# One of 72 gathers an image moved from GpSimd to SyncE, row by row

### Which function is being tuned?

```python
x = x + _L0_conv_ref(_gn(x), conv_w, conv_b)    # relu(xn^T xn)^2 times a linear map
x = x + _L1_conv_ref(_gn(x), ...)               # deformable 3x3 convolution
...
p = p_0 + p_n + offset + ad * p_n               # a position for each pixel and each of 9 taps
fx, fy = (jnp.floor(px), jnp.floor(py))
q_lt_x = jnp.clip(fx, 0, Hp - 1)
...
x_off = g_lt * gather(q_lt_x, q_lt_y) + g_rb * gather(q_rb_x, q_rb_y) \
      + g_lb * gather(q_lt_x, q_rb_y) + g_rt * gather(q_rb_x, q_lt_y)
x_off = x_off * mm
return conv2d(x_off, w_conv, None, ks, 0)
```

### What was edited?

The last gather of each image (group 17, fourth of the group) is no longer made by GpSimd. VectorE makes its 128 indices as one row of integers in one partition, after TensorE has turned the column of positions; SyncE loads them into registers, 16 at a time, and issues one transfer for each of 128 rows, two pieces of 1 KB each, into a buffer of its own. It does so in four quarters of 32 rows in the program for the same image: one before the store of the last image's second half, one before the input load, and two before the store of this image's first half, which the next table's writes follow. ScalarE waits for the four quarters before group 17.

```diff
+ROWS_AT_ONCE, LOADED = 32, 16
...
+        patch_rows = sb("patch_rows", [P, 4 * P])
+        idx_row = sb("idx_row", [1, P], U32)
...
+            def gather_rows(i, par, quarter):
+                if quarter == 0:
+                    sp.wait_ge(indices_ready, i + 1)
+                    sp.sem_inc(rows_admitted, 1)
+                    sp.wait_ge(table_ends, 16 * TABLE_ENDS)
+                    sp.wait_ge(table_written, TABLE_WRITES * (i + 1))
+                    sp.sem_inc(rows_admitted, 1)
+                    need(sp, partial_sums, 3 * GROUP * NG * i)
+                    sp.sem_inc(rows_admitted, 1)
+                for p0 in range(ROWS_AT_ONCE * quarter, ROWS_AT_ONCE * (quarter + 1), LOADED):
+                    _, rows = nc.values_load_multi_w_load_instructions(
+                        idx_row[0:1, p0:p0 + LOADED], engines=[mybir.EngineType.SP], min_val=0,
+                        max_val=FRONT + HP * WP, skip_runtime_bounds_check_because="positions are clipped")
+                    for p, row in enumerate(rows):
+                        sp.dma_start(patch_rows[p0 + p:p0 + p + 1, :].rearrange("p (a c) -> p a c", a=2),
+                                     tables[par][bass.ds(row, 2), :].unsqueeze(0)).then_inc(rows_gathered[quarter], 16)
...
             def body(i, par, stages, load):
+                if "C" in stages:
+                    gather_rows(i, par, 0)
                 if "D" in stages:
                     store(i - 1, 1)
+                if "C" in stages:
+                    gather_rows(i, par, 1)
                 if "A" in stages and load:
...
                 if "C" in stages:
+                    gather_rows(i, par, 2)
+                    gather_rows(i, par, 3)
                     store(i, 0)
...
                     for j in range(GROUP):
+                        if by_rows(g, j):
+                            continue
...
-                act.wait_ge(gathered[g % RING], 16 * GROUP * (NG // RING * i + g // RING + 1))
+                act.wait_ge(gathered[g % RING], 16 * gathers_until(i, g))
+                if g == NG - 1:
+                    for arrived in rows_gathered:
+                        act.wait_ge(arrived, 16 * ROWS_AT_ONCE * (i + 1))
...
+            def row_indices(m):
+                dve.wait_ge(indices_turned, m + 1)
+                for arrived in rows_gathered:
+                    need(dve, arrived, 16 * ROWS_AT_ONCE * m)
+                nc.vector.tensor_scalar(idx_row[:], small[0:1, 0:P], float(FRONT), None,
+                                        ALU.add).then_inc(indices_ready, 1)
...
+            def turn_indices(m, rows_before):
+                pe.wait_ge(b_vector, after(B_VECTOR, "flat", m))
+                pe.wait_ge(row_copied, rows_before)
+                nc.tensor.transpose(small[0:1, 0:P], flat[:, NT - 1, TAPS - 1:TAPS], ident[:]).then_inc(indices_turned, 1)
```

More of the change, by code:

```diff
@@ L188, in program @@
         gathered = [sem(f"gathered{r}") for r in range(RING)]
+        rows_gathered = [sem(f"rows_gathered{k}") for k in range(P // ROWS_AT_ONCE)]
+        rows_admitted = sem("rows_admitted")
+        indices_turned, indices_ready = sem("indices_turned"), sem("indices_ready")
         first_products = sem("first_products")
@@ L200, in program @@
         FILLS = 5
+        TABLE_ENDS, TABLE_WRITES = 8, 96
         predT = small[:, 16:16 + 2 * P].rearrange("p (s q k) -> p s q k", s=2, q=4)
@@ L205, in by_chunk, with by_rows, patches_of, gathers_until @@
             return t.rearrange("p (q s) k -> p s q k", s=2)
+        def by_rows(g, j):
+            return (g, j) == (NG - 1, GROUP - 1)
+        def patches_of(g, j):
+            return patch_rows[:] if by_rows(g, j) else patch[:, g % RING, j, :]
+        def gathers_until(i, g):
+            return (2 * GROUP - 1) * i + GROUP * (g // RING + 1) - 1 if g % RING == RING - 1 and g > RING else \
+                (2 * GROUP - (g % RING == RING - 1)) * i + GROUP * (g // RING + 1)
         def schedule(engine, start, body, tail):
@@ L281, in tail @@
                 sp.wait_ge(stats_admitted, 2 * B)
+                sp.wait_ge(rows_admitted, 3 * B)
                 sp.wait_ge(groups_admitted, NG * B)
@@ L298, in body @@
                         pool.wait_ge(b_vector, after(B_VECTOR, "idx", i))
-                        pool.wait_ge(table_ends, 16 * 8)
-                        pool.wait_ge(table_written, 96 * (i + 1))
+                        pool.wait_ge(table_ends, 16 * TABLE_ENDS)
+                        pool.wait_ge(table_written, TABLE_WRITES * (i + 1))
                     need(pool, partial_sums, 3 * GROUP * (NG * i + g - RING + 1))
@@ L324, in first_product @@
                     col = (GROUP * (g // TAPS) + j) * TAPS + g % TAPS
-                    last = nc.scalar.activation(partial[:, g % 2, j, :], patch[:, g % RING, j, 0:P], ACT.Copy,
+                    last = nc.scalar.activation(partial[:, g % 2, j, :], patches_of(g, j)[:, 0:P], ACT.Copy,
                                                 scale=weight[:, par, 0, col:col + 1])
@@ L672, in start @@
                     positions(0, 0, k)
+                row_indices(0)
                 scale_mix(1, 0)
@@ L692, in slot @@
                 if "B" in stages:
+                    if (g, k) == (17, 7):
+                        row_indices(m)
                     if (g, k) == (4, 10):
@@ L730, in body @@
                                 out=summed[:, g % SUMS, j, :] if c == 3 else partial[:, g % 2, j, :],
-                                in0=patch[:, g % RING, j, CORNER_AT[c] * P:(CORNER_AT[c] + 1) * P],
+                                in0=patches_of(g, j)[:, CORNER_AT[c] * P:(CORNER_AT[c] + 1) * P],
                                 scalar=weight[:, par, c, col:col + 1], in1=partial[:, g % 2, j, :],
@@ L828, in sums @@
                         need(pe, row_copied, 2 * n)
+                        need(pe, indices_ready, n - 1)
                         group_sum(2, mv[:, 1, 0:1], norm_tensor)
@@ L919, in start @@
                         pe.wait_ge(b_vector, after(B_VECTOR, "p0", 0))
+                        turn_indices(0, 2)
+                    if g == FIRST_UNIT + 5:
+                        pe.wait_ge(indices_ready, 1)
                     slot(-1, 1, g, "A")
@@ L947, in slot @@
                         turn_prediction()
+                    if g == 16:
+                        turn_indices(m, 2 * m + (4 if "A" in stages else 2))
                 if "A" in stages:
```

### What does the profiler show before the change?

The page is one execution under the profiler, slowest core; times in us unless marked ns, Lnnn a source line. Parts: engine busy times, 40 slices in busy tenths (PEclk is TensorE's granted clock), DMA queues, the critical chain, the costliest instruction groups (busy, mean ns, idle before and its releaser), DMA issues.

```text
span 2980.9 us, 52587 instructions
## 1 busy us (share of the span) xinstructions
PE 2497.1 (84%) x10246; PEld 1230.4 (41%) x10246; DVE 2244.3 (75%) x8933; ACT 1871.7 (63%) x4482; POOL 2190.6 (73%) x2311
## 2 busy tenths in 40 slices
PE   8888888888888888888888888888888888888765
PEld 4444344444344443444434444443444443444322
DVE  2687777787777777777877777877777777778776
ACT  4666666666666666666666666666666666666533
POOL 0777777777777777777777777777777777777776
PEclk9999999999999999999999999999999999999865
DMA  1777777777777777777777777777777777777776
GB/s 55 216 237 240 236 238 240 227 234 234 238 239 243 219 241 235 238 240 238 224 240 236 238 242 231 232 236 238 240 241 222 241 234 239 242 242 213 235 234 183
DMA packets 285929, 683.04 MB, mean 229 GB/s; under 512 B 42965, under 2 KB 125670, under 8 KB 285670
## 3 DMA queue, kind: packets, MB, share of 16 engines
q0 software_dynamic: 184320, 604.13, 66.8%
q1 hardware_dynamic: 101350, 76.66, 8.1%
HBM read 621.83 MB, written 58.79 MB: 228 GB/s over the span
## 4 chain that ended last, share of the span: by engine, by line
DMA 24%; POOL 22%; issue 17%; DVE 15%; ACT 10%; PE 10%; DVEq 1%; ACTq 1%; POOLq 0%; SPq 0%
DMA patch<-patches,idx 24%; POOL patch L306 22%; DVE partial L729 8%; ACT partial L325 7%; DVE summed L729 3%; PE gramian L785 2%; PE acc L795 1%; PE small L775 1%; PE turned L749 1%; PE conv L757 1%; ACT xg L346 1%; ACT relu L338 1%; ACT tT L359 1%; PE side L768 1%; PE side L769 1%
## 5 line engine op out<-in xcount | busy, mean ns | idle before, releaser
L306 POOL DMA_INDIRECT patch<-patches,idx x2304 | 2189.9, 950 | 775.3 <-issue 566.1
L729 DVE SCALAR_TENSOR_TENSOR partial<-patch,weight,partial 128x128 f32<-128x128 f32 x4608 | 1329.1, 348 | 637.2 <-ACT partial L325 634.7
L325 ACT ACTIVATE partial<-patch,weight 128x128 f32<-128x128 f32 x2304 | 716.1, 359 | 747.4 <-DMA patch<-patches,idx 582.3
L749 PE MATMUL turned<-ident,summed 128*128 128x128 f32 x2304 | 573.8, 321 | 361.2 <-DVE summed L729 334.6
L729 DVE SCALAR_TENSOR_TENSOR summed<-patch,weight,partial 128x128 f32<-128x128 f32 x2304 | 675.6, 338 | 0.1
L749 PEld LDWEIGHTS turned<-ident,summed 128*128 128x128 f32 x2304 | 310.3, 143 | 853.5 <-DVE summed L729 594.5
L757 PE MATMUL conv<-sample,wconv 128*128 128x512 f32 x1152 | 648.9, 648 | 0.0
L785 PE MATMUL gramian<-xg 128*128 128x512 f32 x1024 | 582.2, 652 | 2.0 <-ACT relu L338 1.9
L795 PE MATMUL acc<-sim,tT 128*128 128x512 f32 x1024 | 538.9, 608 | 11.5 <-DVE scaled L532 11.0
L333 ACT ACTIVATE sample<-turned 128x512 f32<-128x512 f32 x576 | 338.4, 588 | 209.1 <-PE turned L749 207.2
L338 ACT ACTIVATE relu<-gramian 128x512 f32<-128x512 f32 x512 | 303.9, 594 | 91.7 <-PE gramian L785 90.7
(11 more groups left out here) (87 smaller groups left out, 1411.0 us busy)
## 6 DMA issues: line engine op xcount, KB each, us to landing
patch<-patches,idx POOLq DMA_INDIRECT x2304, 3.8
patches<-xT SPq DMA_DIRECT2D x128, 256.0 KB
out_dram<-result SPq DMA_DIRECT2D x64, 256.0 KB, 4.0
x_in<-x_dram SPq DMA_DIRECT2D x31, 512.0 KB, 5.6
patches<-xT SPq DMA_DIRECT2D x64, 128.0 KB
wconv<-w_conv_dram SPq DMA_DIRECT2D x1, 576.0 KB, 3.9
x_in<-x_dram SPq DMA_DIRECT2D x2, 256.0 KB, 2.9
wpred<-w_pred_dram SPq DMA_DIRECT2D x1, 135.0 KB, 3.5
```

Of the source, the lines that this page charges most:

```text
L306: nc.gpsimd.indirect_dma_start(patch[:, g % RING, j, :], None, tables[par], bass.IndirectOffsetOnAxis(ap=idx[:, par, col:col + 1], axis=0) ...
L325: last = nc.scalar.activation(partial[:, g % 2, j, :], patch[:, g % RING, j, 0:P], ACT.Copy, scale=weight[:, par, 0, col:col + 1])
L729: nc.vector.scalar_tensor_tensor(out=summed[:, g % SUMS, j, :] if c == 3 else partial[:, g % 2, j, :], in0=patch[:, g % RING, j, CORNER_AT ...
L749: last = nc.tensor.transpose(turned[:, j * P:(j + 1) * P], summed[:, g % SUMS, j, :], ident[:])
```

### What were the times without the change?

| | before |
|---|---|
| median of 3 runs | 2982.31 us (2981.93 to 2982.34) |
| the profiled execution | 2982.77 us |
| its span | 2980.9 us |
| granted TensorE clock, mean | 0.943 |
| PE busy | 2497.1 us (84%) |
| DVE busy | 2244.3 us (75%) |
| ACT busy | 1871.7 us (63%) |
| POOL busy | 2190.6 us (73%) |
| DMA packets | 285929, 683.04 MB |

### What happened to the run time?

Faster: a run takes 0.7% less time than it did.

| | before | after |
|---|---|---|
| median | 2982.12 us (4 runs, 2976.65 to 2982.34) | 2960.59 us (4 runs, 2957.5 to 2962.23) |
| ratio after/before | | 0.993, 95% interval 0.9918 to 0.9942 |
| profiled execution, its span | 2982.77 us, 2980.9 us | 2960.97 us, 2959.2 us |
| granted TensorE clock, mean | 0.943 | 0.930 |

The kernel became 21.5 us (0.7%) faster, a little over half of the 38 us that the prediction's likeliest case stood for (2982 to 2944 us).

What follows compares the result with a forecast made beforehand. The prediction took GpSimd's gathers to bound the kernel: 2982.3 us less 32 x 1.255 = 40 us gives 2942 us, with SyncE's added work absorbed. It forecast 2944 us, range 2936 to 3060.

Steps and rivals of the forecast that it cites:

- the prediction's likeliest case: Whole kernel: one gather of 72 less on GpSimd, SyncE's additions absorbed, 2944 us; faster by over 0.2% had chance 0.60.
- GpSimd bounds the kernel, and a gather less is worth 1.255 us an image, 40 us in all: GpSimd's gathers: one starts every 1.255 us, never stopping for a buffer; dropping one an image takes 40 us off.
- VectorE and ScalarE can follow: VectorE and ScalarE: same work plus one tiny operation; both wait today, so they keep up with the shorter period.
- A row costs SyncE 0.5 us, 64 us an image: SyncE's 128 added transfers and register loads an image: 0.36 us an issue, with register work 0.5 us a row.
- the strongest way to a slower kernel: SyncE: 0.8 us a row, 102 + 4 us an image, late next table, about 3490 us; slower overall had 0.34.
- The rows push the table's writes back by 5 us: SyncE, input load to table writes: half the rows take 32 us where 27 are free; over 20 us slack absorbs it.
- A row may cost 0.6 us before SyncE sets the period: SyncE's issues: a row may cost about 0.6 us before SyncE itself sets the period of an image.
- The DMA engines carry 2300 small packets more an image: DMA engines: some 2300 packets more an image at 0.038 us each, 5.5 us an engine, less 0.8 us.
- the load rises to 80%: DMA engines: load goes from 75% to about 80%; gathers land later, but GpSimd doesn't wait for them.

Runs made afterwards that it cites:

- both variants of the register loads: Changed kernel with each image's last 16 indices loaded again (added loads absent from the program that ran), 2956.68 us; changed kernel with indices loaded 8 at a time, 3001.59 us.

### Why was the prediction right in its direction and off in size?

The main cause of the measured outcome: GpSimd, which bounds the kernel, makes one gather less an image, and nearly half of what that gives is lost again, for the most part because SyncE, busy with the rows (the 2 KB transfers that stand in for the gather), issues the writes of the next image's table in DRAM 11 us later. The last of them is issued 6.7 us ahead of the image's first gather where it was 17.6 us. It takes 4.3 to 7.2 us to land, and 0.9 us pass from there to the gather. In 15 of the 31 images after the first GpSimd waits for it, 13 us together, and each of these waits ends 0.9 us after the table's last landing. With 32 of the 128 rows moved behind the table's writes, and nothing else changed, no wait is left and the kernel takes 2941.5 us instead of 2960.6 us.

- **GpSimd bounds the kernel, and a gather less is worth 1.255 us an image, 40 us in all: right, the exact number partly by luck.** With the gather left out and no rows made in its place the kernel took 2943.4 us against 2983.1 us, 39.7 us less (35 to 45 by the interval). The trace of it gives 33.8 us of this between the first and the last gather, since a gather took 953.1 ns on average and not 950.5, and 4.9 us at the start, where the first gather came at 70.0 and not 74.9 us. That start isn't owed to the missing rows: a kernel with all rows, their indices loaded 8 at a time, began its gathers at 69.9 us as well.
- **VectorE and ScalarE can follow: right.** At 71 gathers without rows GpSimd never waited.
- **A row costs SyncE 0.5 us, 64 us an image: right.** From the issue of an image's first row to that of its last are 64.8 us, with a store and the input load between. In it are eight loads of 16 registers at 1.233 us each (the first just ahead), and within a batch the issues follow each other every 0.41 us, of which 0.228 us are the issue itself. A row of 0.8 us, which the prediction had as the strongest way to a slower kernel (about 3490 us, far outside its own range up to 3060), was not seen. The Trainium skill, "DMA: Bandwidth & Descriptors", section "Latency and other measured facts", gives a floor of some 600 ns for such a load; the trace agrees as far as a floor goes, with 0.787 us for 8 registers and 1.233 us for 16.
- **The rows push the table's writes back by 5 us, which is absorbed by over 20 us: here it failed.** Three terms of that step were mis-sized. Only the half of the rows behind the input load was counted; the other half holds the input load back as well (it is issued 46.0 us ahead of the next first gather now, 54.4 us before: 8.4 us). From the input load to the first write 5.8 us are added, and the six writes go out 3.3 us faster, so the push is 11 us and not 5. The slack was 17.6 us and not over 20. And a write isn't there when it is issued: the landing was given no time, and takes 5.4 us at the median, where it took 3.7 us before. In those images in which GpSimd waited, the first gather came 5.9 to 8.1 us after the last write's issue. So 17.6 - 11 = 6.7 us was left, just at the edge, which is why some images wait and some don't. That no more was lost was luck, as no term of the prediction set it: an image took 89.7 us (mean of images 3 to 28) where it took 89.3 us with 71 gathers and no rows, so the way over the rows, the writes and their landing nearly ties with GpSimd's own gathers. The Trainium skill, "DMA: Bandwidth & Descriptors", section "Anatomy of one DMA — SWDGE (gpsimd) path", puts the fixed part of a DMA issued from GpSimd at about 2 us, most of it the receipt of the last bytes written; these are SyncE's transfers, and here it took 3.7 us before and 5.4 us after from the end of the last issue to the last landing, of which no run separates the receipt. In the stretch of the writes the DMA engines are busy throughout, with the gathers' transfers beside the table's, but they were so before as well (share 1.02 now, 0.98 before). What changed is that the six writes follow each other faster; that this makes the landing longer was not tested by itself.
- **A row may cost 0.6 us before SyncE sets the period: wrong.** Such a bound fits SyncE's work in total, 128 rows and some 10 us of writes in 88.8 us. What sets it is a chain: last sum, rows, table's writes, landing, first gather of the next image, sums. At 0.5 us a row it already set the period in about half of the images. With the indices loaded 8 at a time a row costs 0.02 us more (2.7 us over 128), and the kernel took 3001.6 us instead of 2960.6 us. With 32 rows out of that chain the same loads gave 2945.3 us (one run each).
- **The DMA engines carry 2300 small packets more an image, and the load rises to 80%: over-sized, and with little effect.** No run shows 2300, which would be 18 for each transfer. It was 256 packets an image, two for each transfer, and the share of SyncE's queue rose from 8.1 to 9.3%, that of all queues from 75 to 76%. With the rows made and all 72 gathers too, the kernel took 2988.4 us, 5 us more than with the gathers alone (2 to 7 by the interval), 1.8 us of it waits for the table; with a quarter of the rows behind the writes the kernel can't be told from one without rows (2941.5 and 2943.4 us).

So a forecast of 2942 to 2944 us was the time of the kernel whose table comes on time. Of the 17 to 19 us by which the changed kernel misses it, the trace shows 13 us as waits for the late table. What remains open is small: the other 4 to 6 us, which are no more than two executions of one program differ by, and some 3 us that the rows cost beside 72 gathers and that are no waits.

### What carries over to other kernels?

When work is given to an idle queue, ask what that queue issues behind it, and who waits for that. The queue's total work fitted easily here (some 73 of 89 us), but the next table stood behind it in program order. Draw the whole chain around one period, from the event that lets the new work begin to the first use of what is issued after it, count every piece of the new work that stands ahead, and give the last transfer its time to land; what nobody needs soon goes behind what somebody waits for. Here the moved rows were wanted only by the image's last group.

A wait with a wrong name is found by its place and its length. The profile laid these waits on VectorE, but they stood only at the one instruction of the image that also waits for the table, and each ended 0.9 us after the table's last landing.

### What did the runs show of the hardware?

- A register load on SyncE took 1.233 us for 16 values and 0.787 us for 8 (medians of 256 and 512 loads). By these two points it is about 0.34 us and 0.056 us for each value, an estimate.
- An issue of a 2 KB transfer with its address in a register took 0.228 us on SyncE, where a store of 256 KB or the input load of 512 KB took 0.34 to 0.40 us. Between two such issues in a batch lie 0.41 us from start to start. Such a transfer, two pieces of 1 KB that lie side by side on both ends, shows as two packets: of 8192 in all, 4096 are under 512 B and 4096 hold the 2 KB. The forecast of 2300 packets an image amounts to 18 for each transfer; it was two.
- Six writes of a table (256 or 128 KB each) landed 3.5 to 4.2 us after the last issue where they were issued over 9.2 to 9.8 us, and 5.1 to 5.6 us after it where they were issued over 6.1 to 6.3 us (medians of eight traces). The DMA engines' share was about 1 in the two stretches looked at, 0.98 and 1.02. A GpSimd gather that waited for the table started 0.9 us after the last increment.
- TensorE's mean granted clock went with the place of the table's writes. In the kernels that issue them late it was 0.917 to 0.932 (changed kernel, rows with 72 gathers, both variants of the register loads with all rows ahead), and 0.933 to 0.945 in those that issue them early, with the rows or without. It isn't by itself the cause of the lost time, since the rows with 72 gathers had 0.927 and lost 5 us; what links the two was not tested.
